# Routing and scatter moved from stages of their own into the attention stage, with expert results returned in token order

### Which function is being tuned?

```python
logits = xt @ gate_w.T                          # 4096 x 15
scores = softmax(logits)
topk_w, topk_idx = top_k(scores, 3)
topk_w = topk_w / (sum(topk_w) + 1e-20)
comb = zeros((T, E)).at[arange(T)[:, None], topk_idx].add(topk_w)
h = einsum('td,efd->etf', xt, fc1_w) + fc1_b[:, None, :]
xh, g = h[..., :F], h[..., F:]                  # F = 256
a = gelu(g) * xh * geglu_mult[:, None, :]
yexp = einsum('etf,edf->etd', a, fc2_w) + fc2_b[:, None, :]
y = einsum('etd,te->td', yexp, comb)
ys = shared_expert(xt)                          # hidden width 512
x = layernorm(x + y + ys)
```

### What does the change do?

X gets 16 more columns per token. Inside attention, three rounds after a sequence's own, VectorE takes its top three experts and TensorE counts the rows of each expert; each expert now has a region of fixed size (33 tiles) in the table, so that a sequence's rows are known without the other sequences. One round later GpSimd sends that sequence's tiles (six indirect transfers), the extra columns with them, which hold a code: where each of the token's three results belongs. Two rounds are added at the end of attention. The zeros that filled the whole table give way to one filler tile per expert and a few spare tiles. The routing stage is gone, its softmax and tile lists lie beside the shared expert. An expert tile is found through a list of tile numbers, and its results go by indirect transfer to token order. The last stage loads them with eight plain transfers, and its weighted sums run one sequence pair later than the shared expert, two tiles interleaved. The expert stage runs 2 tiles ahead instead of 3, and waits for a later event before it refills a tile. The shared expert's copy of X ahead of its transposes is gone. The core of the diff, in order:

```diff
+XW = D + 16
+REGION = T // P + 1
...
+            def pick_top(b):
+                v.wait_ge(logits_made, b + 1)
+                for t in tiles(b):
+                    last = nc.vector.max(table.top[:, t, :], table.logits[:, t, 0:NE])
+                last.then_inc(route_step, 1)
+            def pick_index(b):
+                v.wait_ge(route_step, routed(b, TOP))
+                for t in tiles(b):
+                    last = nc.vector.max_index(table.top_i[:, t, :], table.top[:, t, :], table.logits[:, t, 0:NE])
+                last.then_inc(route_step, 1)
...
+            def make_code(b):
+                v.wait_ge(route_step, routed(b, MASK))
+                for s, t in enumerate(tiles(b)):
+                    last = nc.vector.scalar_tensor_tensor(X[:, t, D:D + NE], mask[:, s, :], row_code[:, t:t + 1],
+                                                          hot[:, 1, s, :], ALU.mult, ALU.add)
+                last.then_inc(route_step, 1)
+            def finish_code(b):
+                v.wait_ge(route_step, routed(b, CODE))
+                at = X[:, b * TT:(b + 1) * TT, D:D + NE]
+                nc.vector.scalar_tensor_tensor(at, hot[:, 2, :, :], 2.0, at, ALU.mult, ALU.add).then_inc(route_step, 1)
+            def take_counts(b):
+                v.wait_ge(counted, b + 1)
+                v.wait_ge(route_step, routed(b, CODED))
+                nc.vector.tensor_tensor(slot[:, :, :], ps_m[1][:, :, 0:NE],
+                                        table.next_row[:, b % 2:b % 2 + 1, :].to_broadcast([P, TT, NE]), ALU.add)
+                nc.vector.tensor_tensor(table.next_row[:, 1 - b % 2, :], table.next_row[:, b % 2, :], ps_m[1][:, 0, 16:16 + NE],
+                                        ALU.add).then_inc(route_step, 1)
+            def pick_slots(b):
+                v.wait_ge(route_step, routed(b, SLOT))
+                for j in range(TOPK):
+                    last = nc.vector.tensor_tensor(picked[:, j, :, :], slot[:, :, :], hot[:, j, :, :], ALU.mult)
+                last.then_inc(route_step, 1)
+            def sum_slots(b):
+                v.wait_ge(route_step, routed(b, PICKED))
+                nc.vector.tensor_reduce(slot_f[:, :, :], picked[:, :, :, :], AXX, ALU.add).then_inc(route_step, 1)
+            def take_slots(b):
+                v.wait_ge(route_step, routed(b, ROW))
+                nc.vector.tensor_copy(slot_of[:, :, b * TT:(b + 1) * TT], slot_f[:, :, :]).then_inc(route_step, 1)
...
+            def scatter(b, j):
+                if j == 0:
+                    g.wait_ge(route_step, routed(b, SLOTS))
+                for t in range(b * TT, (b + 1) * TT):
+                    g.indirect_dma_start(
+                        out=slots_dram, out_offset=bass.IndirectOffsetOnAxis(ap=slot_of[:, j, t:t + 1], axis=0),
+                        in_=X[:, t, :], in_offset=None).then_inc(sent, 16)
...
+            def count(b):
+                pe.wait_ge(route_step, routed(b, MASK))
+                nc.tensor.matmul(ps_m[1][:, 0, 0:NE], tri_bf[:, :], mask[:, 0, :], start=True, stop=True)
+                nc.tensor.matmul(ps_m[1][:, 1, 0:NE], ones_bf[:, :], mask[:, 0, :], start=True, stop=False)
+                nc.tensor.matmul(ps_m[1][:, 1, 0:NE], tri_bf[:, :], mask[:, 1, :], start=False, stop=True)
+                for s in range(TT):
+                    last = nc.tensor.matmul(ps_m[1][:, 0, 16:16 + NE], ones_bf[:, :], mask[:, s, :],
+                                            start=(s == 0), stop=(s == TT - 1))
+                last.then_inc(counted, 1)
...
-        @block.gpsimd
-        def _(g):
-            for b in range(B):
-                for t in range(b * TT, (b + 1) * TT):
-                    for j in range(TOPK):
-                        g.indirect_dma_start(
-                            out=slots_dram, out_offset=bass.IndirectOffsetOnAxis(ap=slot_of[:, j, t:t + 1], axis=0),
-                            in_=X[:, t, :], in_offset=None).then_inc(sent[b % 2], 16)
-                if b > 0:
-                    g.wait_ge(sent[(b - 1) % 2], 16 * TT * TOPK * ((b - 1) // 2 + 1))
-                    g.sem_inc(rows_sent, 1)
-            g.wait_ge(sent[(B - 1) % 2], 16 * TT * TOPK * (B // 2))
...
+            sp.wait_ge(tables_made, 1)
+            for e in range(NE):
+                at = sp.value_load(fill_row[0:1, e:e + 1], min_val=0, max_val=NE * REGION * P - P)
+                sp.dma_start(slots_dram[bass.ds(at, P), :], ffn.zero[:, :]).then_inc(tail_filled, 16)
...
+            nc.vector.tensor_tensor(top_f[:, :, :], table.top[:, :, 0:TOPK],
+                                    table.top[:, :, 0:1].to_broadcast([P, NT, TOPK]), ALU.subtract)
+            nc.vector.tensor_tensor(scores, scores, table.top[:, :, 0:1].to_broadcast([P, NT, NE]),
+                                    ALU.subtract).then_inc(shift_made, 1)
+            make_tables()
+            for b in range(half):
                 shared.gated_units(v, b)
-                shared.add_to_x(v, b, rows_sent)
-            steps(v, step)
+                shared.add_to_x(v, b)
+                if b == 0:
+                    make_weights()
+                    take_tables()
...
-        AHEAD = 3
+        AHEAD = 2
         w2 = ffn.e_down
-        xg = [sb(f"xg{j}", [P, D]) for j in range(R)]
+        xg = [sb(f"xg{j}", [P, XW]) for j in range(R)]
+        code, y_row = sb("e_code", [P, R]), sb("e_y_row", [P, R], mybir.dt.uint32)
         xT = [sb(f"e_xT{j}", [P, DC, P]) for j in range(2)]
         hid = [sb(f"e_hid{j}", [P, 1, 2 * FE]) for j in range(2)]
...
+                at = sp.value_load(tile_of[0:1, bass.ds(t, 1)], min_val=0,
+                                   max_val=NE * REGION + SLOT_TILES - T * TOPK // P - 1)
+                sp.dma_start(xg[j % R][:, :].unsqueeze(1), slot_v[:, bass.ds(at, 1), :]).then_inc(x_in[j % R], 16)
...
-                sp.wait_ge(e_y, t + 3)
-                sp.dma_start(y_v[:, bass.ds(t, 1), :], y[j][:, :, :]).then_inc(y_out[j], 16)
 
             steps(sp, step)
+        @block.gpsimd
+        def _(g):
+            for t in range(SLOT_TILES):
+                j = t % R
+                g.wait_ge(e_y, t + 3)
+                g.indirect_dma_start(
+                    out=y_dram, out_offset=bass.IndirectOffsetOnAxis(ap=y_row[:, j:j + 1], axis=0),
+                    in_=y[j][:, 0, :], in_offset=None).then_inc(y_out[j], 16)
             for j in range(R):
...
+                nc.vector.tensor_copy(code[:, j % R:j % R + 1], xg[j % R][:, bass.ds(e + D, 1)])
...
+                nc.vector.tensor_tensor(y_row[:, j:j + 1], code[:, j:j + 1], lane[:, bass.ds(t, 1)], ALU.max)
...
-        @block.gpsimd
-        def _(g):
-            for t in range(NT):
-                if t >= R:
-                    g.wait_ge(used, t - R + 1)
-                for j in range(TOPK):
-                    g.indirect_dma_start(
-                        out=rows[:, t % R, j, :], out_offset=None, in_=y_dram,
-                        in_offset=bass.IndirectOffsetOnAxis(ap=slot_of[:, j, t:t + 1], axis=0)).then_inc(
-                            got[t % R], 16)
...
-            def combine(t):
-                v.wait_ge(got[t % R], 16 * TOPK * (t // R + 1))
+            def combine_pair(t):
+                v.wait_ge(got[t // PER], 16)
                 for j in range(TOPK):
-                    chain.link(nc.vector.scalar_tensor_tensor(
-                        X[:, t, :], rows[:, t % R, j, :], weights[:, t, j:j + 1], X[:, t, :],
-                        ALU.mult, ALU.add))
-                v.sem_inc(used, 1)
-                nc.vector.bn_stats(stats[:, t, :], X[:, t, :]).then_inc(settled, 1)
+                    for u in (t, t + 1):
+                        if j > 0:
+                            v.wait_ge(mixed, t * TOPK + j * 2 - 1 + u - t)
+                        nc.vector.scalar_tensor_tensor(
+                            X[:, u, 0:D], rows[:, u, j, :], weights[:, u, j:j + 1], X[:, u, 0:D],
+                            ALU.mult, ALU.add).then_inc(mixed, 1)
+                for u in (t, t + 1):
+                    v.wait_ge(mixed, (t + 2) * TOPK - 1 + u - t)
+                    nc.vector.bn_stats(stats[:, u, :], X[:, u, 0:D]).then_inc(settled, 1)
...
             for r in range(half):
+                if r > 0:
+                    shared.add_to_x(v, half + r - 1)
+                    combine_pair((r - 1) * PER)
                 shared.gated_units(v, half + r)
-                for t in range(r * PER, r * PER + PER // 2):
-                    combine(t)
-                shared.add_to_x(v, half + r)
-                for t in range(r * PER + PER // 2, (r + 1) * PER):
-                    combine(t)
-                if r in ENDS:
-                    normalise(ENDS.index(r))
+                if r == 5:
+                    normalise(0)
+                if r > 0:
+                    combine_pair((r - 1) * PER + 2)
+                if r == 4:
+                    variance(0)
+            variance(1)
```

(119 more changed lines are left out.)

366 lines of the change are left out of this document (148 added, 218 removed).

### Where does the old version spend its time?

The page is one execution under the profiler, slowest core; times in us unless marked ns, Lnnn a source line. Parts: engine busy times, 40 slices in busy tenths (PEclk is TensorE's granted clock), DMA queues, the critical chain, the costliest instruction groups (busy, mean ns, idle before and its releaser), DMA issues. The chain is left out here.

```text
span 2200.4 us, 31563 instructions
## 1 busy us (share of the span) xinstructions
PE 1694.1 (77%) x9604; PEld 1099.8 (50%) x9605; DVE 1511.8 (69%) x2313; ACT 1064.7 (48%) x2372; POOL 1245.9 (57%) x831
## 2 busy tenths in 40 slices
PE   5678878777887878434788888886593999999885
PEld 4444444444444444122455666553482555555664
DVE  3699999999999999943466666665420444444487
ACT  3677777777777777510333333333120333333321
POOL 0889988898899989854455555520475000000375
PEclk9899999999999999667898889987796999999998
DMA  5555444445555555414754544531552222222244
GB/s 161 116 116 116 111 111 109 116 116 115 116 116 116 115 114 114 91 54 109 177 126 116 130 118 115 118 95 42 191 215 86 74 83 83 83 84 81 81 132 128
DMA packets 199887, 247.04 MB, mean 112 GB/s; under 512 B 24723, under 2 KB 139795, under 8 KB 197716
## 3 DMA queue, kind: packets, MB, share of 16 engines
q1 hardware_dynamic: 183988, 213.60, 38.4%
q0 software_dynamic: 9216, 25.18, 3.5%
q10 hardware_dynamic: 6560, 6.73, 1.2%
HBM read 169.00 MB, written 76.41 MB: 112 GB/s over the span
## 5 line engine op out<-in xcount | busy, mean ns | idle before, releaser
L265 POOL TENSOR_TENSOR inject<-dx_n,bc_n 128x2048 f32<-128x2048 f32 x128 | 579.6, 4540 | 144.7 <-DMA dx_n<-dup_rows 89.1
L398 ACT ACTIVATE ps_h<-delta_n,a_neg 128x256 f32<-128x256 f32 x1024 | 425.1, 463 | 118.5 <-DVE hc L534 82.9
L521 DVE TENSOR_TENSOR_SCAN ps_h<-ps_h,inject 128x1024 f32<-128x1024 f32 x160 | 366.0, 2287 | 24.4 <-ACT ps_h L398 24.4
L2004 POOL DMA_INDIRECT e_rows_in<-slot_results,slot_of x96 | 92.8, 967 | 404.4 <-POOLq L1781 375.5
L1132 DVE TENSOR_REDUCE neg_max<-ps_s 128x2 f32<-128x512 f32 x256 | 174.6, 685 | 195.4 <-PE ps_s L1327 195.2
L1064 ACT ACTIVATE expT<-ps_t 128x512 f32<-128x512 f32 x256 | 150.3, 597 | 308.6 <-PE ps_t L1338 308.1
L521 DVE TENSOR_TENSOR_SCAN h_pool<-ps_h,inject 128x1024 f32<-128x1024 f32 x96 | 218.6, 2277 | 15.3 <-POOL inject L265 13.5
L274 POOL TENSOR_TENSOR h_pool<-h_pool,bc_n 128x1024 f32<-128x1024 f32 x96 | 226.5, 2360 | 0.0
L1934 PE MATMUL e_ps_h<-w,e_xT 128*128 x448 | 217.2, 608 | 7.5 <-issue 6.4
L534 DVE TENSOR_TENSOR hc<-ps_h,bc_n 128x1024 f32<-128x1024 f32 x160 | 195.7, 1223 | 5.9
L1891 DVE TENSOR_TENSOR e_hid<-e_ps_h,b 128x512 f32<-128x512 f32 x112 | 77.5, 692 | 115.7 <-PE e_ps_h L1934 115.7
(11 more groups left out here) (258 smaller groups left out, 3386.1 us busy)
## 6 DMA issues: line engine op xcount, KB each, us to landing
delta_n<-dup_rows SPq DMA_DIRECT2D x128, 256.0 KB, 4.7
dx_n<-dup_rows SPq DMA_DIRECT2D x128, 256.0 KB, 7.5
bc_n<-bc_rows SPq DMA_DIRECT2D x64, 256.0 KB, 4.4
slot_rows<-zero SPq DMA_DIRECT2D x16, 896.0 KB, 4.9
xg<-slot_rows SPq DMA_DIRECT2D x112, 128.0 KB, 2.0
slot_results<-e_y SPq DMA_DIRECT2D x112, 128.0 KB, 1.7
Ks<-k_rows SPq DMA_DIRECT2D x192, 64.0 KB, 3.0
Qs<-q_rows SPq DMA_DIRECT2D x192, 64.0 KB, 3.1
```

Source lines behind the costliest of these rows:

```text
L265: nc.gpsimd.tensor_tensor(inject[:, at:at + 2, :, :], dx_n[c // 2][:, None, :, c % 2, :].to_broadcast([P, 2, JB, L]), bc_n[b % 2][:, 0, nq ...
L398: last = nc.scalar.activation(ps_h[k % 2][:, j, :], delta_n[c // 2][:, j, c % 2, :], ACT.Exp, scale=a_neg[:, c, nq, j:j + 1])
L521: nc.vector.tensor_tensor_scan(out.rearrange("p j t -> p (j t)"), ps_h[k % 2][:, :, :].rearrange("p j t -> p (j t)"), inject[:, k % RING, ...
```

### How fast was the old version?

| what | value |
|---|---|
| median of 3 runs | 2202.32 us (2198.45 to 2208.8) |
| the profiled execution: its own time, its span | 2202.28 us, 2200.4 us |
| busy share of the span: TensorE, VectorE, ScalarE, GpSimd | 77%, 69%, 48%, 57% |
| granted TensorE clock, mean of the span | 0.887 of full speed |
| attention, residual (L1189) of two sequences, two apart | start 1424.94 and 1482.54 us |
| attention, last X written (L1232) | starts at 1526.08 us |
| attention, row maxima (L1132), 256 of them | 174.6 us busy, 195.4 us idle before them for TensorE |
| attention, in the sequence at 1434 us: GpSimd idle before its splits | 5.60, 2.74, 5.71 us |
| expert stage, up matmuls (L1934), 448 of them | 217.2 us busy, 7.5 us idle before them |
| expert stage, VectorE hidden add (L1891), 112 of them | 77.5 us busy, 115.7 us idle before them for TensorE |
| last stage, first gather issued | 2064.34 us |
| last stage, three operations of one tile's weighted sum (L2032) | 0.40 to 0.52 us each |

### Did it help?

The edit hardly moved the run time (+0.3%).

The changed kernel takes 2210.29 us (median of 42 runs, 2203.43 to 2221.95), the kernel before 2203.93 us (42 runs, 2196.73 to 2213.8). The ratio is 1.003, with a 95% interval of 1.0021 to 1.004. The profiled execution has a span of 2209.9 us, against 2200.4 us before.

The account below looks back on a forecast made before the run. Bounds: routing by a VectorE chain, scatters by GpSimd issue, the last stage by a chain with the same 96 issues, experts by TensorE. Sum: 2202 - 26 - 16 - 18 + 11 + 2, given as about 2152 us, range 2124 to 2180.

Parts of the forecast that it names:

- The charge of 0.7 us per sequence for VectorE in attention: Attention: VectorE's row maxima release TensorE, so its added small operations were charged 0.7 us per sequence, 11 us in all.
- The rival that the prediction named: Attention: GpSimd's issues delay splits, VectorE's additions delay maxima, 72 us over 16 sequences, ending about 2213 us; slower given 0.04.
- Two small VectorE operations per tile lie in its slack: Expert stage: two added VectorE operations per tile fit its slack; 2 us charged, including the slower last store.
- The 18 us forecast for the routing stage: Routing: its 33 us leave, but the last sequence's short chain, six issues and a landing keep some 15 us.
- The first gain: Shared expert's eight sequences: without the scatters about 100 us against 127 us, 26 us less.
- The last stage's gain: Last stage: down matmuls begin 23 us earlier, about 7 go back to later sums and normalisation, 16 us less.
- the start of the final down matmuls: Last stage: they would begin at 2159.8 us in place of 2182.9, at 11.75 us per sequence.

### Why was the prediction wrong?

The forecast was 2152 us with a range of 2124 to 2180; measured were 2210.29 us, 0.3% slower than before.

**The main cause.** The transfers did leave the critical path, but the small VectorE operations that made this possible landed on it. Attention, from the first to the last key projection, became 25.6 us longer (454.6 to 480.2 us). The largest part comes from operations with both inputs in SBUF, which ran more than four times as long while GpSimd did arithmetic in SBUF: the pair of instructions that write the code columns took 1.67 us in place of 0.38, and TensorE waited for the V copy behind it, 10.9 us in all, where it had not waited before. With these code operations moved to the end of each round, and nothing else, that wait was gone, attention took 465.6 us and the kernel 2197.1 us: 14.6 of the 25.6 us. In the expert stage two one-element operations per tile cost most of 18.0 us (350.6 to 368.6 us); with them on GpSimd the stage took 353.4 us and the kernel 2195.55 us. With both edits the kernel took 2182.74 us, 1.1% faster than before.

**The charge of 0.7 us per sequence for VectorE in attention was wrong.** It came to 11 us in all, and allowed for no lengthening of the operations beside GpSimd's arithmetic. Attention lost some 2 us per sequence: (25.6 - 3.1) / 11, over the eleven key projections that follow the start of routing. The prediction noted GpSimd's gaps and asked whether its transfers fit into them. They did: with all transfers moved behind the loop attention took 476.9 us, hardly less than 480.2. What was not asked is what GpSimd's arithmetic outside the gaps does to VectorE. The rival that the prediction named, late splits and late maxima for 4.5 us per sequence, ends at 2213 us, close to the measured time, but by luck: it needs 72 us in attention, where 25.6 were lost, and it leaves 2 us for the expert stage and the step between stages, where 27.6 were lost.

**"Two small VectorE operations per tile lie in its slack" was wrong.** VectorE waited 0.66 us per tile for TensorE before. An operation takes 0.15 us, but each stands behind a gap of about 0.5 us in which the engine waits for nothing the profile shows. One such gap was there before, ahead of the result's addition (46.3 / 101 = 0.46 us); the other was hidden in the wait for TensorE and shows now (36.1 us in 96 tiles, 0.38 us per tile). With the two operations' 0.31 us that is 0.69 us per tile, more than the wait could give. So VectorE and not TensorE sets the pace in three tiles of four, although TensorE reads as busy for 98% in both kernels (313.65 and 312.60 of 320 us).

**The end of a stage after indirect transfers was left out.** From the last expert transpose to the last stage's first gate matmul it took 25.7 us in place of 16.1, and 14.8 us with plain stores in place of the indirect ones. This holds 9.6 us of the loss, and the prediction put it at nothing. At the end of attention the last transfer's issue ended at 1576.82 us, and the first gate matmul came at 1590.3 us, 13.5 us later; the routing stage before had ended 4.3 us ahead of it (rows at 1564.28 and 1568.6 us). Before the change the only such place was the end of the scatter stage, where 11.8 us passed from the last transfer's issue (1688.88 us) to the first expert transpose (1700.7 us). The 18 us forecast for the routing stage also counted only one sequence's transfers at the end; three queue up there, as GpSimd's timeline of the kernel after shows:

```profile
1538.00 0.95 POOL L1074 DMA_INDIRECT slot_rows<-X,slot_of  x1 [7.76 <-DVE slot_of L1360]
...
1554.41 0.96 POOL L1074 DMA_INDIRECT slot_rows<-X,slot_of  x1 [9.04 <-DVE slot_of L1360]
...
1575.86 0.96 POOL L1074 DMA_INDIRECT slot_rows<-X,slot_of  x1 [0.30 <-issue]
```

From 1554.41 us on 18 transfers follow one another at 1.26 us, since the last three sequences' rows are known only as attention runs out. Of the forecast 18 us 8.5 came.

**The first gain was right.** With the transfers gone, the shared expert's first half was to save 26 us and saved 29.7 us (132.1 to 102.4 us; the prediction had 127 to 100). Part of this only moved: the 11.8 us after the last transfer's issue stood in this stretch before, and their like now stands at the end of attention. The granted clock of the stretch rose from 0.86 to 0.99, but TensorE was busy for 89.4 us in it before and 90.2 after, so the gain is idle time that left.

**The last stage's gain was right in kind, 16 us forecast and 10.1 measured.** The mis-sized term is the start of the final down matmuls. It assumed TensorE's pace of 11.75 us to the end. The chain of waits of the kernel after shows VectorE taking over in the last three sequences:

```profile
2159.29 5.26 DVE X L2129 x16
...
2172.07 1.57 DVE d_act L1674 x4
...
2183.64 5.42 PE d_ps_y L1725 x16
...
2198.30 3.97 DVE X L2129 x12
```

The normalisation of 16 tiles, 5.26 us at once, holds up the sums, and the down matmuls begin 96.6 us after the first gate matmul, not 92.4. What follows them takes 20.8 us (2189.08 us to the end) against 12.2, so 8.6 us went back, where the prediction gave 7.

**The sum itself.** The prediction's terms, 2202 - 26 - 16 - 18 + 11 + 2, add to 2155 us and not to the 2152 us it gave. This decides nothing. The first 980 us, which the change leaves alone but for the width of X, were 4.6 us longer in this profile; over the changed kernel and its five variants they ran from 980.3 to 987.5 us, so no cause is given.

**What stays open.** With the code operations moved, attention is still 11.0 us above the kernel before. The one-hot operations still reach 1.18 us in it, where they take 0.18. TensorE's wait for VectorE's rotation of the queries stayed long, 38.8 us against 33.8 before. A part of it is an operation that the change did not add: the rotation's last addition, with both inputs in SBUF, took 0.69 us in the kernel before, where GpSimd's cast began 0.06 us after it and took 1.10 us; in the kernel after the cast begins 0.23 us ahead of it and takes 0.61 us, and the addition takes 0.93 us (sequences at 1382.11 and 1374.46 us). And 3.1 us of the change's loss appeared between the fourth and the fifth key projection (1079.41 to 1112.86 us, against 1074.40 to 1104.71 before), ahead of all routing. In all five variants this step was longer too, by 2.5 to 4.5 us; in the changed kernel TensorE waited 2.0 us in it for a load of queries, which it did not before. Why the load came later was not taken apart. Attention of the same code also differed from profile to profile: 480.2, 482.4 and 477.2 us with the changed kernel's, 465.6 and 469.3 us with the code operations late.

### What carries over to other kernels?

Before small work is put into the gaps of a busy loop, look at what the neighbour engine does in the slot, and take an operation with two SBUF inputs at the length that it has beside GpSimd's arithmetic; another slot in the same round can cost nothing. An engine's slack per tile must hold the gaps ahead of its instructions too, not just their durations, and the busy share of the pacing engine does not show when it is used up. Where indirect transfers leave a stage, count what the stage's end costs after them, and how many of them can only start when the work before runs out.

### What was not expected of the hardware?

- The same VectorE instruction of 15 columns took 225 ns alone and up to 1281 ns beside GpSimd's arithmetic. One of 30 columns kept its 0.18 us while GpSimd issued an indirect transfer. With the transfers moved away the stretch passed to other instructions (the mask's median from 180 to 673 ns) without the loop getting shorter by more than 3.3 us.
- The end of a stage in which GpSimd issued indirect transfers takes about 10 us longer. It was seen with 112 transfers spaced 3.3 us apart, and with 96 issued in a row after attention, where 13.6 us passed from the last issue to the next stage's first gate matmul, against 13.5 us with the change. So a queue of data is an unlikely reason; what GpSimd does there was not tried.
- Indirect stores lengthened the expert stage by up to 7.0 us over 112 tiles, in one profile, while VectorE had the two added operations, and by at most 2.8 us without these; how, beyond 0.05 us more ahead of one VectorE operation, was not settled.
